# Power-of-two scales per 1024 rows of V in a masked-softmax kernel, made inside the first score loop

## The chip, the cores and the metric

One core of a Trainium2 chip. The metric is the device time of one execution in microseconds (us), median of the runs. The core's engines each run their own program in order and meet through semaphores: TensorE (PE), VectorE (DVE), ScalarE (ACT), GpSimd (POOL), and SyncE (SP), which issues the transfers.

## What is computed

```python
h = jnp.maximum(_layernorm(x, axis=-1), 0.0)                  # x: 6144 x 128, float32
anchor_adj = jnp.einsum('md,de,ne->mn', h, weight, input)     # 6144 x 6144
scores = jnp.where(adj > 0, anchor_adj, NEG_PAD)
atten = jax.nn.softmax(scores / 0.07, axis=1)
x = x + atten @ input
```

`input` is called V below. Float32 precision is reached with pairs of 16-bit numbers: a value is scaled by a power of two and split into a high part (its 16-bit rounding) and a low part (the remainder), and each product is three matmuls, high by high, high by low, low by high.

## The kernel before

**Tiling.** The rows of x go in 24 pairs of 128-row blocks. A pair `j` takes 24 steps; `G = 24 j + g` counts steps over the whole kernel, and the planner `at(G, first, every, count)` says which later work of which pair falls into step `G`. In step `g` TensorE makes 128 x 512 scores; two steps are a unit of 1024 columns, six units a block. `G` up to 11 is pair 0's first block, `G` 12 to 23 its second. Every engine has its own loop over `G`, and its program order is the order in which it is written.

**The start.** TensorE turns W and V (`transpose_v`, twelve halves of 512 rows; `copy_vt` on ScalarE takes them from the accumulation banks), and projects them to U = W V (`project_v`). VectorE takes the largest magnitude of each unit of V and then of all (`unit_of_v_max`, `v_max`), a matmul with ones adds it over the partitions (`add_magnitudes`), and seven small steps make one scale for U and one for V (`make_scales`). Then `split_ut(h)`: the high part on ScalarE, the low part (`ut_lo`) on VectorE, straight from the bank; the first two ahead of the loop, the others in steps 0 to 9, each after the scores of its step. V is split too (`split_v(u)`, `v_hi` on ScalarE from step 14 on, `v_lo` on VectorE a step later).

**The score loop.** `scores(j, g)` writes the bank of unit `n % 2`, so it waits for `masked_done` of the unit two before. VectorE makes the mask of a unit in place over the adjacency (`make_mask`, L690) and adds it to the scores while it takes their maximum (`add_mask`, L707), into a slot of `probs`. `row_max` gives ScalarE's `exponent` its bias. Half of the exponentials are turned by TensorE (`turn_tile`), split by ScalarE (`split_hi`, L534) and VectorE (`split_lo`, L727); half are split by ScalarE and GpSimd (`plane_hi`, `plane_lo`) and turned by a transfer. `multiply_tile` then multiplies by V. Turned V lies in slots 4 to 9 of `probs` in the beginning, V itself in slots 10 to 15, and a first mask and sum into one of those waits until what lies there is done with.

**The next pair's h.** VectorE's `row_stats` and `row_moments` in steps 4 and 5, GpSimd's `normalise` (six small steps, then two passes) in step 8, TensorE's `transpose_h` in step 18, ScalarE's `scale_h` in 19, GpSimd's `split_h` in 20. `scores(j, 0)` waits for it (`h_lo_done`).

## Time and profile before

| | us |
|---|---|
| median of 3 runs | 948.72 |
| the runs | 947.90, 948.79, 948.72 |
| profiled execution | 947.57 |
| its span | 945.7 |
| TensorE busy in the span | 913.4 (97%) |
| VectorE busy | 814.0 (86%) |
| ScalarE busy | 712.9 (75%) |
| GpSimd busy | 517.2 (55%) |
| TensorE's mean granted clock | 0.996 of the full one |

All times in the text are from the start of the span. A row of the timeline has its start, its duration, engine, line, operation, the tile written and those read, the shape, and in brackets how long the engine was idle before it and what ended that. "x2" joins instructions of one kind that follow each other. A busy share counts a stretch as busy from the first matmul's issue to the last one's end, so a busy TensorE is not one at its peak.

### The profile page before, as it was taken

How to read it: one execution, taken by the hardware profiler on the slowest of the kernel's cores; microseconds unless marked ns; L12 is line 12 of the kernel's file. 1: busy time of each engine (PE TensorE's matmuls, PEld its weight loads, DVE VectorE, ACT ScalarE, POOL GpSimd, SP SyncE). 2: the span in 40 equal slices, each digit the busy share in tenths (PEclk: the TensorE clock that was granted, in tenths of full speed). 3: DMA queues.
4: the chain of work that ended last, by engine and by line, in shares of the span. 5: the costliest groups of instructions: out<-in, count | busy, mean ns of one | idle time of the engine just before them, and what ended most of it. 6: DMA issues, size and time to landing. Idle time of an engine off the chain costs nothing. (4 is left out here: it accounts for less than half of the span.)

```text
span 945.7 us, 19245 instructions
## 1 busy us (share of the span) xinstructions
PE 913.4 (97%) x6507; PEld 663.1 (70%) x6507; DVE 814.0 (86%) x1523; ACT 712.9 (75%) x1544; POOL 517.2 (55%) x798
## 2 busy tenths in 40 slices
PE   4859999999999999999999999999999999999997
PEld 3326777777777777777777777777777777777776
DVE  4899889889988888898898988888888988998863
ACT  4457778777777877777877777877777877777786
POOL 1117656556566466565565565664665655656444
PEclk9999999999999999999999999999999999999999
DMA  9569999999999999999999999999999999999856
GB/s 309 193 229 234 262 264 250 251 251 247 278 264 253 267 267 280 256 264 267 263 285 274 275 252 266 268 249 279 269 260 269 243 277 242 276 252 272 160 102 114
DMA packets 328752, 237.24 MB, mean 251 GB/s; under 512 B 306256, under 2 KB 315600, under 8 KB 316368
## 3 DMA queue, kind: packets, MB, share of 16 engines
q1 hardware_dynamic: 328656, 236.04, 101.7%
q8 instruction: 51, 0.84, 0.4%
q14 instruction: 45, 0.37, 0.1%
HBM read 157.35 MB, written 3.15 MB: 170 GB/s over the span
## 5 line engine op out<-in xcount | busy, mean ns | idle before, releaser
L363 POOL TENSOR_TENSOR planes<-probs,planes 128x256 f16<-128x256 f32 x576 | 416.1, 744 | 362.1 <-ACT planes L545 362.1
L707 DVE CUSTOM_DVE_ANT_0 probs<-ps_scores,adj_in,s_unscale 128x1024 f32<-128x1024 f32 x288 | 368.4, 1279 | 18.5 <-issue 0.9
L553 ACT ACTIVATE probs<-probs,exp_bias 128x1024 f32<-128x1024 f32 x288 | 331.9, 1152 | 15.9 <-DVE exp_bias L721 15.9
L534 ACT CAST pt_hi<-ps_pt 128x512 f16<-128x512 f32 x288 | 167.9, 583 | 183.3 <-PE ps_pt L433 181.8
L727 DVE TENSOR_TENSOR pt_lo<-ps_pt,pt_hi 128x512 f16<-128x512 f32 x288 | 197.6, 686 | 86.3 <-ACT pt_hi L534 85.4
L417 PE MATMUL ps_scores<-ut_hi,h_hi 128*128 128x512 f16 x576 | 219.0, 380 | 17.4 <-DVE unit_max L707 12.5
L419 PE MATMUL ps_scores<-ut_hi,h_lo 128*128 128x512 f16 x576 | 219.0, 380 | 0.0
L418 PE MATMUL ps_scores<-ut_lo,h_hi 128*128 128x512 f16 x576 | 218.8, 380 | 0.0
L690 DVE TENSOR_SCALAR adj_in<-adj_in 128x1024 f32<-128x1024 int32 x288 | 216.2, 751 | 0.0
L545 ACT CAST planes<-probs 128x256 f16<-128x256 f32 x576 | 203.3, 404 | 0.1
L433 PEld LDWEIGHTS ps_pt<-ident,probs 128*128 128x128 f32 x1152 | 144.2, 141 | 53.4 <-issue 0.7
L433 PE MATMUL ps_pt<-ident,probs 128*128 128x128 f32 x1152 | 173.7, 274 | 0.0
L457 PE MATMUL ps_out<-pt_hi,v_hi 128*128 128x256 f16 x576 | 157.0, 273 | 1.8 <-DVE pt_lo L727 1.7
L457 PE MATMUL ps_out<-planes_t,v_hi 128*128 128x256 f16 x576 | 157.0, 273 | 0.0
L458 PE MATMUL ps_out<-planes_t,v_lo 128*128 128x256 f16 x576 | 157.0, 273 | 0.0
L459 PE MATMUL ps_out<-planes_t,v_hi 128*128 128x256 f16 x576 | 157.0, 273 | 0.0
L459 PE MATMUL ps_out<-pt_lo,v_hi 128*128 128x256 f16 x576 | 157.0, 273 | 0.0
L458 PE MATMUL ps_out<-pt_hi,v_lo 128*128 128x256 f16 x576 | 157.0, 273 | 0.0
L419 PEld LDWEIGHTS ps_scores<-ut_hi,h_lo 128*128 128x128 f16 x576 | 56.5, 98 | 68.3 <-issue 0.6
L417 PEld LDWEIGHTS ps_scores<-ut_hi,h_hi 128*128 128x128 f16 x576 | 56.4, 98 | 36.4 <-DVE unit_max L707 14.8
L457 PEld LDWEIGHTS ps_out<-pt_hi,v_hi 128*128 128x128 f16 x576 | 56.3, 98 | 22.8 <-DVE pt_lo L727 2.3
L458 PEld LDWEIGHTS ps_out<-pt_hi,v_lo 128*128 128x128 f16 x576 | 56.4, 98 | 21.0
(67 smaller groups left out, 667.9 us busy)
## 6 DMA issues: line engine op xcount, KB each, us to landing
adj_in<-adj SPq DMA_DIRECT2D x96, 1536.0 KB, 7.3
planes_t<-planes SPq DMA_TRANSPOSE x288, 6.5
x_in<-x SPq DMA_DIRECT2D x6, 512.0 KB, 4.0
probs<-v SPq DMA_DIRECT2D x6, 512.0 KB, 6.7
y<-out_sb SPq DMA_DIRECT2D x24, 128.0 KB, 3.0
w_sb<-w SPq DMA_DIRECT2D x1, 64.0 KB, 3.5
```

What stands on the lines that cost most here:

```text
L363: last = nc.gpsimd.tensor_tensor(planes[:, s, 1, :, b, :], p, planes[:, s, 0, :, b, :], ALU.subtract)
L417: nc.tensor.matmul(dst, h_hi[:, j % 2, rows_of], ut_hi[:, cols], start=True, stop=False)
L418: nc.tensor.matmul(dst, h_hi[:, j % 2, rows_of], ut_lo[:, cols], start=False, stop=False)
L419: last = nc.tensor.matmul(dst, h_lo[:, j % 2, rows_of], ut_hi[:, cols], start=False, stop=True)
L433: last = nc.tensor.transpose(ps_pt[:, t % 2, c, b, :], probs[:, slot[j, b, u], col:col + P], ident[:])
L457: nc.tensor.matmul(acc, v_hi[:, v], hi, start=(p == first_of[j] and c == 0), stop=False)
L458: nc.tensor.matmul(acc, v_lo[:, v], hi, start=False, stop=False)
L459: last = nc.tensor.matmul(acc, v_hi[:, v], lo, start=False, stop=(p == last_of[j] and c == CH_TILE - 1))
L545: nc.scalar.copy(planes[:, s, 0, :, b, :], p).then_inc(plane_hi_done, 1)
L553: nc.scalar.activation(piece, piece, ACT.Exp, bias=exp_bias[:, b:b + 1], scale=1.0, accum_out=unit_sum[:, b, u:u + 1]).then_inc(exp_done[b ...
L690: nc.vector.tensor_scalar(adj_in[:, s, t, :].bitcast(F32), adj_in[:, s, t, :], 0.0, MASKED, ALU.is_le, ALU.mult).then_inc(mask_ready, 1)
L707: nc.vector.tensor_tensor_reduce(out=probs[:, slot[j, b, u], :], in0=ps_scores[:, n % 2, :], in1=adj_in[:, n // ADJ_UNITS % ADJ_RING, n % ...
```

## The change

Each unit of V gets a scale of its own for U, made one unit ahead of the scores. The seven steps for all of V become five per unit (`scale_u`) and five later for V (`scale_v`). The bound's matmul is made per unit (`add_v_magnitudes`), into the bank of the unit's own scores, and so waits for `masked_done` of the unit two before. The first twelve steps are written out of the step loop on TensorE, ScalarE, VectorE and GpSimd, with turning, projecting and splitting of V in them. ScalarE makes the high part of U and a scaled copy in full precision (into `planes`, a ring of four), from which GpSimd takes the low part; V is scaled in place by ScalarE in one pass and rounded in a second, and GpSimd takes its low part in four passes of 128 x 256. GpSimd's order in pair 0 is: 24 passes for U, V 0, V 1, the next h, V 2, V 3, its low part, V 4, V 5. V lies in slots 12 to 17 (18 slots for 16). W and the first two blocks of x are loaded ahead of V, and the first six units of the adjacency one by one between those of V.

```diff
-PROB_SLOTS = 16
+PROB_SLOTS = 18
-    SPLIT_V = HALF + 2
+    SPLIT_V = {HALF: 0, HALF + 1: 1, HALF + 4: 2, HALF + 7: 3, HALF + 10: 4, HALF + 13: 5}
-    V_SLOT = 10
+    V_SLOT = 12
+    U_RING = 4
...
+            def ut_remainder(h):
+
+                pool.wait_ge(ut_full_done, h + 1)
+                pool.wait_ge(ut_hi_done, h + 1)
+                for c in range(0, BANK, TILE):
+                    cols = slice(h * BANK + c, h * BANK + c + TILE)
+                    last = nc.gpsimd.tensor_tensor(ut_lo[:, cols], u_full(h)[:, c:c + TILE], ut_hi[:, cols],
+                                                   ALU.subtract)
+                last.then_inc(ut_lo_done, 1)
+
+            def v_remainder(u):
+                pool.wait_ge(v_hi_done, u + 1)
+                for c in range(0, UNIT, TILE):
+                    cols = slice(u * UNIT + c, u * UNIT + c + TILE)
+                    last = nc.gpsimd.tensor_tensor(v_lo[:, cols], v_stage[:, cols], v_hi[:, cols], ALU.subtract)
+                last.then_inc(v_lo_done, 1)
...
-            for G in range(END):
+            for h in range(HALF):
+                ut_remainder(h)
+            for G in range(HALF, END):
                 j, g = divmod(G, STEPS)
+                if G in SPLIT_V:
+                    v_remainder(SPLIT_V[G])
...
-                if g == 8 and j < PAIRS - 1:
+                if g == (8 if j else HALF + 2) and j < PAIRS - 1:
                     normalise(j + 1)
...
+            def add_v_magnitudes(u):
+                pe.wait_ge(v_max_done, u + 1)
+                if u == 1:
+                    pe.wait_ge(scale_step, W_STEPS)
+                if u >= 2:
+                    pe.wait_ge(masked_done, u - 1)
+                nc.tensor.matmul(ps_bound(u), ones[:], magnitude[:, u:u + 1], start=True, stop=True
+                                 ).then_inc(v_bound_ready, 1)
...
+            for u in range(UNITS):
+                project_v(2 * u)
+                if u >= 1:
+                    add_v_magnitudes(u)
+                for h in (2 * u, 2 * u + 1):
+                    if h > 2 * u:
+                        project_v(h)
+                    if h + 2 < HALF:
+                        transpose_v(h + 2)
+                    if h >= 2:
+                        scores(0, h - 2)
+            scores(0, HALF - 2)
+            scores(0, HALF - 1)
+            for G in range(HALF, END):
...
+                act.wait_ge(scale_step, W_STEPS + U_STEPS * u + 4)
+                nc.scalar.activation(ut_hi[:, cols], ps_ut(h), ACT.Copy, scale=u_scale[:, u:u + 1]
                                      ).then_inc(ut_hi_done, 1)
+                if h >= U_RING:
+                    act.wait_ge(ut_lo_done, h - U_RING + 1)
+                nc.scalar.activation(u_full(h), ps_ut(h), ACT.Copy, scale=u_scale[:, u:u + 1]
+                                     ).then_inc(ut_full_done, 1)
...
+                nc.scalar.activation(v_stage[:, cols], v_stage[:, cols], ACT.Copy, scale=v_scale[:, 0:1]
+                                     ).then_inc(v_scaled, 1)
+                act.wait_ge(v_scaled, u + 1)
+                nc.scalar.copy(v_hi[:, cols], v_stage[:, cols]).then_inc(v_hi_done, 1)
...
+            for u in range(1, UNITS):
+                scale_u(u)
+                if u + 1 < UNITS:
+                    unit_of_v_max(u + 1)
+                else:
+                    scale_v()
+                make_mask(u - 1)
+                add_mask(0, 0, u - 1)
+            make_mask(UNITS - 1)
+            add_mask(0, 0, UNITS - 1)
+            row_max(0, 0)
+            for G in range(HALF, END):
...
-                if g == 4 and j + 1 < PAIRS:
+                if g == (4 if j else HALF + 1) and j + 1 < PAIRS:
                     row_stats(j + 1)
```

TensorE before, in steps 7 and 8: the scores of a step, then a projection (`ps_out` holds projected V, the turned V lies in `probs`).

```order
L417 MATMUL ps_scores<-ut_hi,h_hi 128x512 [waits ut_lo_done]
L418 MATMUL ps_scores<-ut_lo,h_hi 128x512
L419 MATMUL ps_scores<-ut_hi,h_lo 128x512
L403 MATMUL ps_out<-probs,w_t 128x512 [waits ut_lo_done,vt_copied]
L417 MATMUL ps_scores<-ut_hi,h_hi 128x512 [waits masked_done,ut_lo_done]
```

TensorE after, one unit of the loop from the first projection on, up to the next one's bound (L536).

```order
L463 MATMUL ps_out<-probs,w_t 128x512 [waits ut_hi_done,ut_full_done,vt_copied]
L536 MATMUL ps_scores<-magnitude,ones 128x1 [waits masked_done,v_max_done]
L552 MATMUL ps_pt<-ident,probs 128x128 [waits vt_copied,v_loaded4]
L552 MATMUL ps_pt<-ident,probs 128x128 x3
L477 MATMUL ps_scores<-ut_hi,h_hi 128x512 [waits masked_done,ut_lo_done]
...
L463 MATMUL ps_out<-probs,w_t 128x512 [waits ut_hi_done,ut_full_done,vt_copied]
L552 MATMUL ps_pt<-ident,probs 128x128 [waits vt_copied]
L552 MATMUL ps_pt<-ident,probs 128x128 x3
L477 MATMUL ps_scores<-ut_hi,h_hi 128x512 [waits ut_lo_done]
...
L536 MATMUL ps_scores<-magnitude,ones 128x1 [waits masked_done,v_max_done]
```

The turning of V moved into the unit, and a bound's matmul stands ahead of each unit's scores that waits for a finished mask and sum.

GpSimd before, from the first h to the first plane: nothing but the next h.

```order
L354 TENSOR_TENSOR h_lo<-h_full,h_hi 128x256 [waits h_scaled,rstd_step]
L334 TENSOR_SCALAR variance<-moments 128x2 [waits moments_done]
...
L348 TENSOR_SCALAR h_norm<-x_in,moments,rstd 128x128 [waits ht_ready,rstd_step]
L348 TENSOR_SCALAR h_norm<-x_in,moments,rstd 128x128
L354 TENSOR_TENSOR h_lo<-h_full,h_hi 128x256 [waits h_scaled]
L363 TENSOR_TENSOR planes<-probs,planes 128x2x128 [waits plane_hi_done] x8
```

GpSimd after, from the last remainder of U on.

```order
L400 TENSOR_TENSOR ut_lo<-planes,ut_hi 128x256
L408 TENSOR_TENSOR v_lo<-probs,v_hi 128x256 [waits v_hi_done]
L408 TENSOR_TENSOR v_lo<-probs,v_hi 128x256 x3
...
L371 TENSOR_SCALAR variance<-moments 128x2 [waits moments_done]
...
L385 TENSOR_SCALAR h_norm<-x_in,moments,rstd 128x128
L408 TENSOR_TENSOR v_lo<-probs,v_hi 128x256 [waits v_hi_done]
...
L391 TENSOR_TENSOR h_lo<-h_full,h_hi 128x256 [waits h_scaled]
```

Two V remainders (eight passes) now stand ahead of the normalisation, and two more ahead of h's low part.

## Rows read from the trace of the kernel before

**Rows 1.** The page's totals: busy time, share of the span, instructions of each engine.

```profile
PE 913.4 (97%) x6507; PEld 663.1 (70%) x6507; DVE 814.0 (86%) x1523; ACT 712.9 (75%) x1544; POOL 517.2 (55%) x798
```

**Rows 2.** TensorE's waits from 82 to 945 us: total, times, longest.

```profile
PE ps_out L457 <- DVE pt_lo L727: 1.7, 5, 0.5
```

**Rows 3.** Busy time by stretch: us, engines (instructions), clock, DMA share, GB/s.

```profile
22.70:44.00 21.30, 19.50 (x59) 7.38 (x60) 17.77 (x32) 7.91 (x11) 3.86 (x8) 0.93 0.55 221
44.00:62.00 18.00, 9.94 (x43) 3.49 (x40) 17.14 (x25) 9.34 (x13) 0.67 (x1) 1.00 0.56 204
62.00:82.00 20.00, 15.53 (x86) 9.52 (x87) 19.08 (x36) 14.71 (x31) 13.46 (x20) 0.91 0.73 212
```

**Rows 4.** Timeline of the start, to the first score matmul.

```profile
8.40 2.50 DVE L639 TENSOR_REDUCE v_unit_max<-probs 128x1 f32<-128x1024 f32 x2
...
8.83 4.89 PE L482 MATMUL ps_pt<-ident,probs 128*128 128x128 f32 x24
...
11.24 1.22 DVE L639 TENSOR_REDUCE v_unit_max<-probs 128x1 f32<-128x1024 f32 x1 [0.33 <-DMA probs<-v]
...
22.78 0.58 PE L417 MATMUL ps_scores<-ut_hi,h_hi 128*128 128x512 f16 x1 [3.18 <-DVE ut_lo L675]
```

**Rows 5.** Timeline: the marks of the sum, at steps 12, 13, 25, 28, 29, 33.

```profile
43.47 0.38 PE L417 MATMUL ps_scores<-ut_hi,h_hi 128*128 128x512 f16 x1
...
44.11 0.38 PE L417 MATMUL ps_scores<-ut_hi,h_hi 128*128 128x512 f16 x1
...
64.84 1.28 DVE L707 CUSTOM_DVE_ANT_0 probs<-ps_scores,adj_in,s_unscale 128x1024 f32<-128x1024 f32 x1
...
68.11 0.58 ACT L534 CAST pt_hi<-ps_pt 128x512 f16<-128x512 f32 x1 [1.38 <-PE ps_pt L433]
...
72.07 1.28 DVE L707 CUSTOM_DVE_ANT_0 probs<-ps_scores,adj_in,s_unscale 128x1024 f32<-128x1024 f32 x1
...
77.67 1.27 DVE L707 CUSTOM_DVE_ANT_0 probs<-ps_scores,adj_in,s_unscale 128x1024 f32<-128x1024 f32 x1
```

**Rows 6.** Timeline: copies, high parts, sums, a projection, a mask, high parts of V.

```profile
14.57 1.10 ACT L569 COPY probs<-ps_pt 128x512 f32<-128x512 f32 x2 [0.23 <-PE ps_pt L482]
...
21.07 1.26 ACT L576 ACTIVATE ut_hi<-ps_out,scale 128x512 f16<-128x512 f32 x2 [2.63 <-DVE s_unscale L669]
...
27.31 1.27 DVE L707 CUSTOM_DVE_ANT_0 probs<-ps_scores,adj_in,s_unscale 128x1024 f32<-128x1024 f32 x1
...
28.10 1.02 PE L403 MATMUL ps_out<-probs,w_t 128*128 128x512 f32 x2
...
29.17 0.68 DVE L690 TENSOR_SCALAR adj_in<-adj_in 128x1024 f32<-128x1024 int32 x1
...
30.55 1.28 DVE L707 CUSTOM_DVE_ANT_0 probs<-ps_scores,adj_in,s_unscale 128x1024 f32<-128x1024 f32 x1
...
51.32 2.19 ACT L581 ACTIVATE v_hi<-probs,scale 128x1024 f16<-128x1024 f32 x2
```

**Rows 7.** GpSimd: timeline rows with a mask beside them, the passes' spread and mean.

```profile
34.39 0.23 POOL L334 TENSOR_SCALAR variance<-moments 128x2 f32<-128x2 f32 x1 [23.84 <-DVE moments L627]
...
37.17 1.59 POOL L348 TENSOR_SCALAR h_norm<-x_in,moments,rstd 128x128 f32<-128x128 f32 x2
...
66.50 2.44 POOL L363 TENSOR_TENSOR planes<-probs,planes 128x256 f16<-128x256 f32 x2 [0.45 <-ACT planes L545]
...
67.25 1.17 DVE L690 TENSOR_SCALAR adj_in<-adj_in 128x1024 f32<-128x1024 int32 x1
...
L363 POOL TENSOR_TENSOR planes<-probs,planes x576: 662/672/1355, 64.8 to 936.5; 128x256 f16<-128x256 f32 x192
```

**Rows 8.** Timeline of TensorE around step 28.

```profile
66.19 0.39 PE L417 MATMUL ps_scores<-ut_hi,h_hi 128*128 128x512 f16 x1 [2.13 <-DVE unit_max L707]
...
67.87 0.63 PE L417 MATMUL ps_scores<-ut_hi,h_hi 128*128 128x512 f16 x1
```

**Rows 9.** TensorE in one single us: busy, granted clock, DMA share, GB/s.

```profile
23.00:24.00 1.00, 1.00 (x3) 0.50 0.99 418
```

More of the change, by code:

```diff
@@ L616, in row_stats @@
             def row_stats(j):
-                dve.wait_ge(x_loaded, 16 * (j // X_PAIRS + 1))
+                if j == 0:
+                    dve.wait_ge(first_x_loaded, 16)
+                else:
+                    dve.wait_ge(x_loaded, 16 * (j // X_PAIRS + 1))
                 for b in range(2):
@@ L656, in step, with scale_v @@
+            def scale_v():
+                taken = [W_STEPS + U_STEPS * UNITS]
                 def step(ins):
@@ L688, in make_mask @@
                 s = k % ADJ_RING
-                dve.wait_ge(adj_loaded[s], 16 * (k // ADJ_RING + 1))
+                if n < UNITS:
+                    dve.wait_ge(first_adj_loaded[n], 16)
+                else:
+                    loads = k // ADJ_RING + (1 if s >= UNITS // ADJ_UNITS else 0)
+                    dve.wait_ge(adj_loaded[s], 16 * loads)
                 nc.vector.tensor_scalar(adj_in[:, s, t, :].bitcast(F32), adj_in[:, s, t, :], 0.0, MASKED,
@@ L760, in _ @@
                     make_mask(G // 2)
-                if g == 4 and j + 1 < PAIRS:
+                if g == (4 if j else HALF + 1) and j + 1 < PAIRS:
                     row_stats(j + 1)
-                if g == 5 and j + 1 < PAIRS:
+                if g == (5 if j else HALF + 2) and j + 1 < PAIRS:
                     row_moments(j + 1)
```

194 lines of the change are left out of this document (108 added, 86 removed).

## The prediction

> **What bounds the kernel now.** I read the page's totals first, then the waits of TensorE, then the same engines by stretch, and only then single instructions. TensorE is busy 97% of the span [rows 1]. The waits after 82 us show that this is a real bound: in 863 us the largest group of its waits is 1.7 us [rows 2]. From 82 us on the kernel is one dense stream of matmuls, the change touches none of them, and the other engines have room. So a change before that point is worth exactly the distance by which it shifts the start of the dense stream. The stretches before it are another matter [rows 3]: between 22.7 and 44 VectorE is busy 17.8 of 21.3 us, between 44 and 62 17.1 of 18.0 us while TensorE works 9.9, and between 62 and 82 19.1 of 20. VectorE sets the pace there, after a start in which all 6144 rows of V must be loaded, turned and measured before the first score at 22.78 [rows 4]. The whole sum is therefore made on three marks of the profile before: step 12 (the first score matmul after the six first units) starts at 43.47, VectorE begins the mask and sum of unit 12 at 64.84, and that of unit 16 at 77.67 [rows 5].
>
> **Part 1: the start and the first six units.** The first score no longer waits for the whole V. Unit 0 of V lands between 7.8 (11.24 less two spacings of 1.7) and 8.4 [rows 4]; I take 8.1, since its load is issued at the same place. TensorE then turns two halves at the low clock, 4.89 / 6 = 0.8 each, VectorE takes the unit's maximum (1.2), the bound's matmul takes 0.3, h is normalised and turned, and the first projection ends near 12.4 at the low clock (1.7 instead of 0.9). ScalarE then does per half of V a high part, a full-precision part and a copy of the turned V: 0.63 + 0.63 + 0.55 = 1.8 [rows 6]. Two halves bring us to the bound of unit 1, at 15.5: its projection waits for the second copy at 14.35, then 0.85 and 0.3.
>
> From there one unit is a loop. TensorE's program after the bound of unit u: turn V (0.43, half of the 0.8 at the low clock), scores (0.65, from 43.47 to 44.11 [rows 5]), project (0.86, its 1.02 less the drain [rows 6]), turn V (0.43), scores (0.65), 3.0 in all, 3.2 with the drain of the last. VectorE's, beside it: five small operations in 0.9, maximum of the next unit 1.2, mask 0.7, so 2.8, which is hidden. Then the mask's sum (1.25 with its accumulator [rows 6]), and only then may the next bound be made (0.3 to 0.35 with the hand-overs), since it is written into the bank that the sum has just read. **The loop is 3.2 + 1.25 + 0.35 = 4.8.** ScalarE (3.7) and GpSimd (four passes of 0.74, 3.0) fit inside it. The bounds come at 15.5, 20.3 and so on to 34.7 for unit 5. From that one the last high and full parts end 3.5 later, GpSimd's two remainders 1.55 after that, and the last two score groups end at 5.7: step 12 starts at 40.4. **Before: 43.47; 3.1 gained.** Before, a unit took 3.24 (27.31 to 30.55 [rows 6]); the loop is 1.6 slower, and what is gained is that it begins 7 us earlier. Of the 12 x 0.75 = 9.0 us of remainders that leave VectorE nothing else arrives.
>
> **Part 2: steps 12 to 25.** VectorE loses 6 x 1.28 = 7.7 us of V remainders: a unit could take 0.7 + 1.25, some 2.0, instead of 3.22. But TensorE's transposition of the next h, at step 18, waits for GpSimd's normalisation, and that is now behind two V remainders; step 24 waits for the low part of h, behind two more. Before, GpSimd stood idle there (23.84 before the deviation [rows 7]). ScalarE scales V 0 at 38.3 and makes its high part by 40.5 (two passes of 1.1 where there was one [rows 6]). A pass of GpSimd on 128x256 is 0.662 at best, 0.672 at the median, 1.355 at worst [rows 7]; I take 0.74, nearest to the median, as a few passes meet a mask. Two remainders are 8 x 0.74 = 6.0: 46.5. Deviation and normalisation took 34.39 to 38.76, 4.4: 50.9. VectorE has finished units 6, 7 and 8 by 48.9 and waits. TensorE has idled 3.3 us then, and after 3.2 us before 22.78 the clock granted was 0.50 of the full one, 1.2 GHz [rows 4, 9]; so step 19 takes 1.3, and unit 9 is masked at 53.6, units 10 and 11 at 56.0 and 57.9. Row maximum: 58.3. On GpSimd 6.0 for V 2 and 3 and 0.67 for h end at 57.6, when TensorE is free as well, so the second wait costs next to nothing at this price. Unit 12 begins at 59.1. **Before: 64.84; 5.7 gained so far.** With passes of 0.66 the wait at step 18 ends 0.7 sooner. With passes of 1.0, step 24 comes 16 x 0.26 = 4.1 later, at 61.7, unit 12 at 63.1, and 1.7 are gained.
>
> The Trainium skill speaks against this part: its page "SBUF — State Buffer", section "Who interferes with whom", says that VectorE in a two-port mode and GpSimd exclude each other for a whole instruction. The trace agrees: a mask took 1.17 instead of 0.68 beside two passes that took 2.44 instead of 1.30 [rows 7]. What that can cost at most is the slower rival below, priced from those rows.
>
> **Part 3: steps 25 to 36.** ScalarE gets the second pass over V 5 after the first exponential of the second rows. From the bias at 58.3: exponential 1.2, two passes 2.2, high plane 0.7, exponential 1.2, high plane 0.7: the first high part of a turned tile begins at 64.4, where before it was 68.11. VectorE's remainder of it ends at 65.7, the next one waits for ScalarE (exponential, then 0.58) to 66.9, and unit 14 begins at 67.5 instead of 72.07 [rows 5]. 4.6 are left of the gain. TensorE idles twice here, some 2 us each. Before, an idle of 2.13 was followed by matmuls of 0.63 instead of 0.39 (67.87 against 66.19: the low clock [rows 8]), for which nobody waited. If that comes at step 32, the tile's transposition and product are 1.6 later and VectorE waits for them: 3.0 are left. If the clock stays, 4.6. I see nothing that decides between the two and take 3.8.
>
> **Edits at nothing.** The split loads: 512 KB of the adjacency at the 221 GB/s of a whole stretch [rows 3] take 2.4, so V comes at most 4.1 apart instead of 1.7. From 9.8 that brings V 5 at 26, and it is wanted at 31; each adjacency unit is there by then too. If the spacing were 6, V 5 would come at 34 and the cost would be some 3. The slots (18 for 16) move only which buffer is taken; nothing waits for one after 82 [rows 2]. Six bound matmuls more on TensorE are in the loop.
>
> **The sum.** Span before 945.7, its execution 947.57, so 1.9 lie around it; the median of the runs is 948.72, 1.15 above that execution. The gain of 3.8 is subtracted from the median: **944.9**, a span of some 941.9.
>
> **Rivals.** (a) *GpSimd becomes the chain, and the kernel is slower.* If every pass costs 1.22, as in the pair 2.44 [rows 7], step 12 is at 41.4, and step 24 comes at 41.5 + 16 x 1.22 + 4.4 + 0.7 = 66.1; unit 12 begins at 67.6, 2.8 later than before: 951.5. For it speaks that masks are 2 us apart, denser than later. Against it: the median pass is 0.67, and a mask covers a third of the time. It decides from 1.1 a pass (40.5 + 16 x 1.11 + 5.1 + 1.4 = 64.8). (b) *Half of that*, passes of 1.0: 1.7 gained at unit 12, and ScalarE has caught up by then: 947.0, no change that a measurement can tell. (c) *The low clock in the loop.* Then its 3.0 are 6.0 and a unit is 7.9, five of them 15 more: 961. It needs idles like those of 3.2 or 2.1; in the loop TensorE idles less than 1 in 4.8, and with such gaps it kept its clock from 26 to 44 before. (d) *A quicker loop*: if the hand-overs are half as long as taken, V 0 is there at 7.8, passes are 0.66 and the clock stays, 1 + 0.7 + 0.8 more: 942.4. (e) *The change does not do what it says*: the order shows the remainders on GpSimd and the bounds in the loop, so this is out, but for the first score, which might wait for something else in the start: 2 us more would leave 1.8.
>
> **How the numbers follow.** Forecast (between 3.0 and 4.6 gained, with 1 either way for the loop, of which 0.2 a round is 1.0) 0.60; (d) 0.15; (b) and (e) 0.15; (a) 0.06; (c) and anything else that is slower 0.04. Range 941.8 to 947.6: it leaves out (a), (c) and half of (b)'s tail, 0.1 in all, and a little below. A difference of 0.2%, 1.9 us, is about what a measurement of this kernel can tell from none: faster (below 946.8) 0.78, same 0.14, slower 0.08.
>
> **What the profile after would show.** First score near 16 and step 12 at 40.4; units 0 to 5 masked 4.8 apart, with TensorE's wait for the sum ahead of each small bound matmul; one idle of 3 us on TensorE at the transposition of h, released by GpSimd; VectorE's mask of unit 12 at 59; the first high part at 64.4, unit 16 at 73 to 75; nothing changed after. I am wrong if the units are 5.5 apart (then some hand-over or ScalarE is in the loop), if GpSimd's V passes are over 1.0, or if a wait appears in the dense stream.

## The result, and the profile after

The changed kernel takes 943.95 us (median of 5 runs, 942.45 to 944.38) where the kernel before, timed beside it on the same chip, took 948.79 (5 runs). The ratio is 0.9946, 95% interval 0.9932 to 0.9961: 4.8 us faster. The forecast of 944.9 was 0.95 too high, and the time lies inside its range.

One caution for reading the traces: the profiled execution of after is its slowest (944.38, span 942.4), that of before was faster than all its timed runs (947.57, span 945.7). So the two spans differ by 3.3 only, and single marks between the traces are good to 1 to 2 us: in the seven kernels that share the start and the loop of after (after itself and runs 1, 2, 3, 6, 8 and 11), unit 0 is masked between 16.44 and 17.29. Unit 5 lies between 39.50 and 41.18: runs 1, 2 and 11 move VectorE's statistics to that place too, and in the trace of run 1 alone the clock did not fall at the end of the first block.

The page's totals answer to [rows 1]: TensorE has 12 records of small matmuls more (six bounds, two records each), VectorE has lost 10 us of work, and GpSimd and ScalarE have gained 34 and 12.

```profile
PE 916.2 (97%) x6519; PEld 665.6 (71%) x6519; DVE 803.7 (85%) x1533; ACT 724.8 (77%) x1562; POOL 551.7 (59%) x846
```

Busy time by stretch, the same three stretches and columns as [rows 3]:

```profile
22.70:44.00 21.30, 16.58 (x67) 7.82 (x67) 15.21 (x42) 15.12 (x24) 14.41 (x22) 0.92 0.60 233
44.00:62.00 18.00, 13.00 (x45) 4.79 (x44) 14.18 (x25) 11.96 (x18) 15.12 (x23) 0.81 0.63 234
62.00:82.00 20.00, 16.05 (x108) 10.73 (x107) 17.46 (x33) 16.82 (x37) 18.35 (x28) 1.00 0.85 200
```

VectorE was busy 17.8, 17.1 and 19.1 us of them; now it is 15.2, 14.2 and 17.5. No engine is full in any of the stretches. What sets the pace is no longer the work of one engine but work of several in turn, with hand-overs between them. The main waits of the first 80 us show where (total, times, longest):

```profile
DVE probs L810 <- PE ps_scores L479: 7.6, 7, 3.0
...
PE ps_scores L477 <- DVE unit_max L810: 4.8, 6, 1.9
...
PE ps_scores L477 <- POOL ut_lo L400: 2.9, 2, 2.0
PE ps_out L448 <- POOL h_norm L385: 2.7, 1, 2.7
...
PE ps_scores L536 <- DVE unit_max L810: 2.5, 4, 0.6
```

The timeline of the start and the loop. L745 is the maximum over a unit of V, L536 the bound's matmuls, L754 the first small operation on the bound, L810 the mask's sum (before: L707), L477 the first matmul of a score group (before: L417).

```profile
5.98 1.22 DVE L745 TENSOR_REDUCE magnitude<-probs 128x1 f32<-128x1024 f32 x1 [0.79 <-DMA probs<-v]
...
14.27 0.22 DVE L754 TENSOR_SCALAR u_bound<-ps_scores,w_bound 128x1 f32<-128x1 f32 x1 [4.12 <-PE ps_scores L536]
...
14.49 0.38 PE L477 MATMUL ps_scores<-ut_hi,h_hi 128*128 128x512 f16 x1
...
22.20 1.28 DVE L810 CUSTOM_DVE_ANT_0 probs<-ps_scores,adj_in,s_unscale 128x1024 f32<-128x1024 f32 x1 [0.57 <-PE ps_scores L479]
...
23.64 0.35 PE L536 MATMUL ps_scores<-magnitude,ones 128*128 128x1 f32 x2 [0.62 <-DVE unit_max L810]
...
24.10 0.22 DVE L754 TENSOR_SCALAR u_bound<-ps_scores,w_bound 128x1 f32<-128x1 f32 x1 [0.61 <-PE ps_scores L536]
...
24.87 0.69 ACT L659 ACTIVATE ut_hi<-ps_out,u_scale 128x512 f16<-128x512 f32 x1 [1.53 <-DVE s_unscale L762]
...
27.12 1.28 DVE L810 CUSTOM_DVE_ANT_0 probs<-ps_scores,adj_in,s_unscale 128x1024 f32<-128x1024 f32 x1 [0.57 <-PE ps_scores L479]
```

One round reads: sum of unit 1 at 22.20 (1.28), bound matmul at 23.64 after a wait for that sum, then turning, scores and projection on TensorE without a gap, and the sum of unit 2 at 27.12, as soon as its scores are there. That is 4.92 a unit: TensorE and VectorE wait for each other in turn. The high part of U at 24.87 belongs to unit 3 and is needed only in the next round.

The timeline of the rest: the end of the first block, the second h, and the marks of the sum.

```profile
37.97 0.39 PE L477 MATMUL ps_scores<-ut_hi,h_hi 128*128 128x512 f16 x1 [1.97 <-POOL ut_lo L400]
...
39.68 0.61 PE L477 MATMUL ps_scores<-ut_hi,h_hi 128*128 128x512 f16 x1 [0.89 <-POOL ut_lo L400]
39.74 5.52 POOL L408 TENSOR_TENSOR v_lo<-probs,v_hi 128x256 f16<-128x256 f32 x8
...
40.93 0.63 PE L477 MATMUL ps_scores<-ut_hi,h_hi 128*128 128x512 f16 x1
...
46.05 0.23 POOL L371 TENSOR_SCALAR variance<-moments 128x2 f32<-128x2 f32 x1 [0.79 <-DVE moments L722]
...
50.85 0.69 PE L448 MATMUL ps_out<-ident,h_norm 128*128 128x128 f32 x2 [2.75 <-POOL h_norm L385]
51.33 0.63 PE L477 MATMUL ps_scores<-ut_hi,h_hi 128*128 128x512 f16 x1
...
56.26 0.67 POOL L391 TENSOR_TENSOR h_lo<-h_full,h_hi 128x256 f16<-128x256 f32 x1
...
60.03 1.28 DVE L810 CUSTOM_DVE_ANT_0 probs<-ps_scores,adj_in,s_unscale 128x1024 f32<-128x1024 f32 x1
...
64.95 0.57 ACT L614 CAST pt_hi<-ps_pt 128x512 f16<-128x512 f32 x1
...
69.12 0.39 PE L477 MATMUL ps_scores<-ut_hi,h_hi 128*128 128x512 f16 x1 [1.91 <-DVE unit_max L810]
...
73.38 1.28 DVE L810 CUSTOM_DVE_ANT_0 probs<-ps_scores,adj_in,s_unscale 128x1024 f32<-128x1024 f32 x1
```

Matmuls of 0.61 to 0.63 where 0.38 is usual are the low clock: from 39.68, and again from 50.85 to 56.4. The marks against those of [rows 5]:

| mark | before | forecast | after | gained, forecast | gained |
|---|---|---|---|---|---|
| step 12, score matmul | 43.47 | 40.4 | 40.93 | 3.1 | 2.5 |
| unit 12, mask's sum | 64.84 | 59.1 | 60.03 | 5.7 | 4.8 |
| first high part of a turned tile | 68.11 | 64.4 | 64.95 | 3.7 | 3.2 |
| unit 14 | 72.07 | 67.5 | 67.78 | 4.6 | 4.3 |
| unit 16 | 77.67 | 73 to 75 | 73.38 | 3.8 | 4.3 |

The shift is 4.29 at unit 16 and 4.28 at the last one, 287; at single units between them it is 3.98 to 4.64. The dense stream is otherwise as before, but TensorE has one new wait at the very end. The waits of TensorE after 82, and the place:

```profile
PE ps_out L517 <- DVE pt_lo L831: 1.7, 5, 0.5
...
PE ps_out L517 <- DMA planes_t<-planes: 0.8, 1, 0.8
```

```profile
937.78 0.28 PE L517 MATMUL ps_out<-planes_t,v_hi 128*128 128x256 f16 x1 [0.84 <-DMA planes_t<-planes]
```

4.3 less 0.84 is 3.5, and the spans differ by 3.3. The first group is that of [rows 2], unchanged. The last transfer of planes takes longer from its issue to its landing (issues of the DMA view, with the median us at the end of the row). Before, from 938 to 943.5:

```profile
planes_t<-planes SPq DMA_TRANSPOSE x1, 3.1
```

After, from 933.8 to 939.3, with one row of the queues:

```profile
q8 instruction: 1, 0.02, 1.1%
...
planes_t<-planes SPq DMA_TRANSPOSE x1, 4.7
```

An instruction fetch lies beside it, which lies elsewhere in before.

### The profile page after: what moved, and what is told of

It reads as the page before. It is cut to its first block and busy times, and to the rows that moved or that the text cites. A ratio compares the mean times of both kernels' runs of the same rounds, so it can differ in the third digit from the quotient of the medians.

```text
span 942.4 us, 19391 instructions
## 1 busy us (share of the span) xinstructions
PE 916.2 (97%) x6519; PEld 665.6 (71%) x6519; DVE 803.7 (85%) x1533; ACT 724.8 (77%) x1562; POOL 551.7 (59%) x846
## 5 line engine op out<-in xcount | busy, mean ns | idle before, releaser
L417 POOL TENSOR_TENSOR planes<-probs,planes 128x256 f16<-128x256 f32 x576 | 415.2, 743 | 344.6 <-ACT planes L627 344.6
L810 DVE CUSTOM_DVE_ANT_0 probs<-ps_scores,adj_in,s_unscale 128x1024 f32<-128x1024 f32 x288 | 368.6, 1280 | 24.8 <-PE ps_scores L479 7.6
L477 PE MATMUL ps_scores<-ut_hi,h_hi 128*128 128x512 f16 x576 | 220.3, 382 | 7.7 <-DVE unit_max L810 4.8
L518 PEld LDWEIGHTS ps_out<-pt_hi,v_lo 128*128 128x128 f16 x576 | 56.4, 98 | 21.0
L518 PEld LDWEIGHTS ps_out<-planes_t,v_lo 128*128 128x128 f16 x576 | 56.4, 98 | 20.9
```

The costliest lines, as they stand in the source:

```text
L417: last = nc.gpsimd.tensor_tensor(planes[:, s, 1, :, b, :], p, planes[:, s, 0, :, b, :], ALU.subtract)
L477: nc.tensor.matmul(dst, h_hi[:, j % 2, rows_of], ut_hi[:, cols], start=True, stop=False)
L518: nc.tensor.matmul(acc, v_lo[:, v], hi, start=False, stop=False)
L810: nc.vector.tensor_tensor_reduce(out=probs[:, slot[j, b, u], :], in0=ps_scores[:, n % 2, :], in1=adj_in[:, n // ADJ_UNITS % ADJ_RING, n % ...
```

## The experiments

Each edit is made on the changed kernel, and each run is timed beside the kernel before. Two marks of each trace serve as a common scale: unit 5, where the first block ends, and unit 16, whose shift against after is still there at unit 287, within 0.1, in every trace but that of run 8. The difference of the two does not contain the scatter of the start, but it does contain what the clock did: at step 32 it fell in the traces of runs 9 and 11 and not in that of after, which makes 1.5 to 1.7 of their last column. The ratios hold to 0.0012 to 0.0015 in most rows, over 1 us, and the kernel before was at 948.15 to 948.54 beside runs 1 to 12 and at 948.79 beside after, so a difference of 1 us between two medians of the table is not clear of noise.

| kernel | median us | ratio to before, 95% | unit 5 | unit 16 | 5 to 16 |
|---|---|---|---|---|---|
| before | 948.79 | | 43.91 | 77.67 | 33.76 |
| after | 943.95 | 0.9946 [0.9932, 0.9961] | 41.18 | 73.38 | 32.20 |
| 1 moments early | 943.73 | 0.9948 [0.9936, 0.9961] | 39.50 | 71.28 | 31.78 |
| 2 normalisation first | 942.82 | 0.9942 [0.9929, 0.9956] | 40.49 | 72.32 | 31.83 |
| 3 V 5 two steps earlier | 942.44 | 0.9935 [0.9923, 0.9947] | 40.74 | 71.35 | 30.61 |
| 4 bound a unit ahead | 939.76 | 0.9911 [0.9897, 0.9924] | 36.24 | 68.77 | 32.53 |
| 5 all four | 938.21 | 0.9883 [0.9865, 0.9902] | 34.93 | 67.16 | 32.23 |
| 6 V remainders on VectorE | 946.46 | 0.9974 [0.9962, 0.9986] | 40.33 | 75.58 | 35.25 |
| 7 U remainders on VectorE | 945.00 | 0.9965 [0.9952, 0.9978] | 41.23 | 73.79 | 32.56 |
| 8 V passes doubled | 955.44 | 1.0065 [1.004, 1.009] | 40.59 | 81.94 | 41.35 |
| 9 first x whole | 945.96 | 0.9970 [0.9959, 0.9982] | 41.26 | 74.90 | 33.64 |
| 10 adjacency behind V | 944.45 | 0.9961 [0.9949, 0.9974] | 41.06 | 72.07 | 31.01 |
| 11 normalisation and h's low part first | 941.51 | 0.9926 [0.9912, 0.9940] | 40.31 | 71.63 | 31.32 |
| 12 all of 5, and h's low part first | 934.07 | 0.9850 [0.9837, 0.9864] | 35.29 | 63.28 | 27.99 |

**1. Is the wait at step 18 that for V's remainders, or for the moments?** The profile after shows GpSimd waiting 0.79 for the moments. They are computed earlier here.

```diff
+            row_stats(1)
+            row_moments(1)
             make_mask(UNITS - 1)
...
-                if g == (4 if j else HALF + 1) and j + 1 < PAIRS:
+                if j and g == 4 and j + 1 < PAIRS:
                     row_stats(j + 1)
-                if g == (5 if j else HALF + 2) and j + 1 < PAIRS:
+                if j and g == 5 and j + 1 < PAIRS:
                     row_moments(j + 1)
```

> The changed kernel, with VectorE's statistics and moments of the next h moved from steps 13 and 14 to just ahead of the mask of unit 5, where VectorE idles 2.08 us; GpSimd's order unchanged. In the changed kernel's trace GpSimd finishes V 0 and V 1 at 45.26, then waits 0.79 us for the moments, and h is normalised at 50.8. Theory A (the prediction's: the V remainders are what holds the normalisation up): GpSimd starts the deviation at 45.3 instead of 46.05, so step 18's transposition comes 0.8 us earlier and the kernel is 0.8 us faster, 943.1. Theory B (the moments themselves hold it up, since they were moved nine steps later than before): the wait of some 3 us at the transposition falls by clearly more than 1 us. Rival C (the wait is covered and costs nothing): 943.95.

GpSimd's wait is gone, and TensorE waits as long as before. The timeline:

```profile
45.20 0.23 POOL L371 TENSOR_SCALAR variance<-moments 128x2 f32<-128x2 f32 x1
...
50.02 0.44 PE L448 MATMUL ps_out<-ident,h_norm 128*128 128x128 f32 x2 [3.13 <-POOL h_norm L385]
```

0.2 by the median is not to be told from nothing, and from unit 5 to unit 9 it takes 11.64 where after takes 11.68. The trace's 2.1 at unit 16 are nearly all there at unit 5 already, where this execution had no low clock. Part of the 0.79 went into the passes themselves: the eight took 5.98 here and 5.52 in after, 0.46 more, which is what one more pass that meets a mask costs (1.12 instead of 0.67). So the two causes end within a microsecond of each other, and taking away this one alone is worth nothing that these runs can show.

**2. The normalisation ahead of V's remainders**, on top of 1.

```diff
                 ut_remainder(h)
+            normalise(1)
             for G in range(HALF, END):
...
-                if g == (8 if j else HALF + 2) and j < PAIRS - 1:
+                if j and g == 8 and j < PAIRS - 1:
                     normalise(j + 1)
```

> As e1_moments_early, and GpSimd normalises the next h ahead of the remainders of V 0 and V 1. Deviation and normalisation take 4.4 us from 39.7, so h is normalised at 44.1, and step 18 (at 47.3) waits no more. Theory A: TensorE's 2.75 us idle at the transposition goes, with it the stretch at the low clock from 50.85 to 56.4; unit 9 is masked from 50.0 instead of 52.86, unit 11 from 54.0 instead of 57.62; the low part of h comes at 56 and unit 12 begins at 57.4 instead of 60.03. ScalarE's chain from the bias on starts 3.5 us earlier: 3 to 3.5 us faster, 940.5 to 941. Rival C (the stall is covered by GpSimd's chain to the low part of h, which stays as long): not more than 1 us faster, 943.

The wait at step 18 is gone, and the next one appears, at step 24. Waits and timeline:

```profile
PE ps_scores L478 <- POOL h_lo L391: 4.7, 1, 4.7
```

```profile
43.67 12.35 POOL L408 TENSOR_TENSOR v_lo<-probs,v_hi 128x256 f16<-128x256 f32 x16
55.98 1.21 POOL L391 TENSOR_TENSOR h_lo<-h_full,h_hi 128x256 f16<-128x256 f32 x1
```

VectorE sums unit 9 3.2 earlier than in after and unit 12 at the same time: GpSimd's 16 passes, not the normalisation, are the chain, and h's low part stands behind all of them. By the median 1.1 is gained, which is at the edge of the noise; the trace has 1.06 at unit 16.

**3. V 5 scaled two steps earlier**, so that ScalarE has it behind it before the second rows' exponentials.

```diff
-    SPLIT_V = {HALF: 0, HALF + 1: 1, HALF + 4: 2, HALF + 7: 3, HALF + 10: 4, HALF + 13: 5}
+    SPLIT_V = {HALF: 0, HALF + 1: 1, HALF + 4: 2, HALF + 7: 3, HALF + 10: 4, HALF + 11: 5}
```

> The changed kernel, with the scaling and splitting of V 5 at step 23 instead of 25, so that ScalarE does it ahead of the first exponential of the second rows, in the 3.84 us in which it waits for the bias. Theory A (ScalarE's two passes over V 5 stand in the chain from the bias to the first high part): the first high part of a turned tile starts 2.1 us earlier (62.9 instead of 64.95), unit 14 begins at 65.7 instead of 67.78, and the kernel is 2.0 us faster, 941.9. Rival C (TensorE or VectorE would be as late anyway): within 0.3 us of 943.95.

The first high part of a turned tile starts at 62.55 instead of 64.95, unit 16 at 71.35, and from unit 5 to unit 16 it takes 1.6 less. The median says 1.5. ScalarE's two passes over V 5 were on the path, as part 3 of the prediction had them. (By the ratios, whose intervals overlap, it would be 1.0.)

**4. The bound made a whole unit ahead**, so that the bound matmul needs the sum of the unit before last.

```diff
                 if u >= 2:
-                    pe.wait_ge(masked_done, u - 1)
+                    pe.wait_ge(scale_step, W_STEPS + U_STEPS * (u - 2) + 2)
+                if u >= 4:
+                    pe.wait_ge(masked_done, u - 3)
 ...
+                if u + 2 < UNITS:
+                    unit_of_v_max(u + 2)
```

> The changed kernel, with each unit's bound made one unit earlier: its small matmul stands ahead of the scores of the same bank instead of behind the mask and sum, and VectorE's five steps run a unit ahead. Theory A (the loop is TensorE's path plus the mask's sum plus the bound, in a ring): the loop of 4.91 us loses TensorE's 0.62 us of waiting and the later part of the sum, becomes TensorE-bound at 4.3, and step 12 starts 2.5 to 3 us earlier; 2.5 us faster in the end, 941.5. Rival C (the low-part chain through ScalarE and GpSimd sets the loop): 4.9 stays, 943.95.

The timeline of the sums:

```profile
21.33 1.28 DVE L814 CUSTOM_DVE_ANT_0 probs<-ps_scores,adj_in,s_unscale 128x1024 f32<-128x1024 f32 x1
...
25.39 1.28 DVE L814 CUSTOM_DVE_ANT_0 probs<-ps_scores,adj_in,s_unscale 128x1024 f32<-128x1024 f32 x1
...
29.33 1.28 DVE L814 CUSTOM_DVE_ANT_0 probs<-ps_scores,adj_in,s_unscale 128x1024 f32<-128x1024 f32 x1 [1.41 <-PE ps_scores L479]
```

A unit takes 3.9 to 4.2 instead of 4.9 (the fourth, which has no V left to turn, 3.0), unit 5 comes 4.9 earlier and the kernel is 4.2 faster than after. The edit takes the sum, the bound and VectorE's five steps out of the round together. That chain was in the round, as the prediction's loop had it, and it was worth more than I expected of it.

**5. All four edits together.** The edits are those above.

> The edits of e1 to e4 together: moments early, h normalised ahead of the V remainders, V 5 split at step 23, bounds a unit ahead. Theory A: three stretches in a row, so the parts add: 2.5 + 3.3 + 1.5 = 7.3 us faster than the changed kernel, 936.7, 12 us below the kernel before. Rival C (GpSimd's chain from U's last remainder to the low part of h sets step 24 whatever comes ahead of it): the parts add up to 4 to 5 us only, 939 to 940.

5.7 faster than after, where 7.3 were expected. The timeline shows what is late next, and what it brings with it:

```profile
38.64 12.90 POOL L408 TENSOR_TENSOR v_lo<-probs,v_hi 128x256 f16<-128x256 f32 x16
...
52.22 0.61 PE L478 MATMUL ps_scores<-ut_hi,h_hi 128*128 128x512 f16 x1 [5.36 <-POOL h_lo L391]
```

**6. V's remainders back on VectorE**, as in before, the rest as in after.

```diff
-                if G in SPLIT_V:
-                    v_remainder(SPLIT_V[G])
...
+            def v_remainder(u):
+                cols = slice(u * UNIT, (u + 1) * UNIT)
+                dve.wait_ge(v_hi_done, u + 1)
+                nc.vector.tensor_tensor(v_lo[:, cols], v_stage[:, cols], v_hi[:, cols], ALU.subtract
+                                        ).then_inc(v_lo_done, 1)
...
+                if G - 1 in SPLIT_V:
+                    v_remainder(SPLIT_V[G - 1])
```

> One part undone: VectorE takes the low parts of V again, one step after ScalarE's high parts (128x1024, both inputs in the on-chip memory, about 1.2 us each); all else as changed. Theory A (VectorE has room in this stretch, in which it waits 3.0 us for step 18, and GpSimd is not what holds the normalisation, but the moments are): five passes of 1.28 = 6.4 less the 3.3 idle, unit 12 begins near 63.1 instead of 60.03, and the end is 3 us later, 947.0. Rival C (VectorE's time counts in full): 7.7 us later, 951.6. Rival D (GpSimd's remainders cost as much as VectorE's): 943.95.

2.5 slower than after by the median, 3.05 from unit 5 to unit 16. That is the worth of this part of the change, give or take 1. TensorE waits 3.5 for the normalised h here too, though GpSimd has no V remainder ahead of it: VectorE has a remainder of its own ahead of the moments (unit 5 to moments 5.5, in after 4.6), and GpSimd's normalisation takes 3.03 beside VectorE's remainders instead of 1.97.

**7. U's remainders on VectorE**, one scalar_tensor_tensor per half instead of ScalarE's full-precision part and GpSimd's two passes.

```diff
-            for h in range(HALF):
-                ut_remainder(h)
...
+                nc.vector.scalar_tensor_tensor(out=ut_lo[:, cols], in0=ps_ut(h), scalar=u_scale[:, h // 2:h // 2 + 1],
+                                               in1=ut_hi[:, cols], op0=ALU.mult, op1=ALU.subtract
...
+                split_ut(2 * u)
                 make_mask(u - 1)
+                split_ut(2 * u + 1)
                 add_mask(0, 0, u - 1)
```

> The other part undone: VectorE takes the low parts of U from the accumulation bank as before (0.75 us per half), ScalarE makes no full-precision copy, GpSimd does nothing in the first block. Theory A (the ring of the loop: VectorE's 2.9 us beside TensorE's 3.2 become 4.3 and are now the longer side): the loop is 5.8 instead of 4.91 us, five times, less 1.6 us that the last remainders end sooner: 3 us later, 947. Rival C (VectorE's 9 us count in full): 953. Rival D (the loop is TensorE's alone): 943.95 or 1.6 us less.

The round is 5.6 (unit 1 at 22.48, unit 2 at 28.06, unit 3 at 33.65), near what was expected, and yet unit 5 is at 41.23, where after has 41.18: without GpSimd's two passes at the end, the last unit follows 2.1 after the one before, where it follows 4.3 after it in after. By the median the kernel is 1.05 slower than after, where 3 were expected. That median hides two groups: six of its eleven executions took 944.3 to 945.0, the trace among them, and five took 946.3 to 947.8 at a lower mean clock (0.995 to 0.996, against 0.998 in five of the six). No trace shows what the five lost; the mean of all eleven, 945.7, and the ratio to before put the loss nearer 2 than 1. What the one trace does show is that two parts of the change that look independent pay for each other.

**8. Each V pass made twice**, the first into a spare buffer: the price of a pass, doubled. The extra passes are no part of the computation. As the spare buffer lies in `planes`, GpSimd also waits for its own last unit and ScalarE's later planes for all of V's remainders; the trace shows no wait of ScalarE for them.

```diff
+                    nc.gpsimd.tensor_tensor(spare[:, c:c + TILE], v_stage[:, cols], v_hi[:, cols], ALU.subtract)
                     last = nc.gpsimd.tensor_tensor(v_lo[:, cols], v_stage[:, cols], v_hi[:, cols], ALU.subtract)
```

> The changed kernel, with every pass of GpSimd over V made twice (the first of two into a spare buffer): 2.8 us more per unit of V. This prices the slower rival of the prediction, in which GpSimd's passes cost 1.22 us and more. Theory A (GpSimd's chain through step 18 and step 24): h is normalised at 55.5, the low part of h comes at 67.3 instead of 56.93, unit 12 begins at 68.8, 8.8 us later; ScalarE catches up a part, and the end is 6.5 to 8 us later, 950.5 to 952. Rival C (the passes are covered by other work): 944.

Waits, and two passes of the timeline, one alone and one that met a mask:

```profile
PE ps_out L453 <- POOL h_norm L387: 7.5, 1, 7.5
...
PE ps_scores L482 <- POOL h_lo L393: 7.0, 1, 7.0
```

```profile
41.65 0.67 POOL L412 TENSOR_TENSOR planes<-probs,v_hi 128x256 f16<-128x256 f32 x1
42.28 1.12 POOL L413 TENSOR_TENSOR v_lo<-probs,v_hi 128x256 f16<-128x256 f32 x1
```

A pair of passes took 1.49 from start to start (39.14 to 51.03 for eight), 0.80 more than one in after (eight in 5.52, 0.69 each); unit 12 starts at 70.07, 10.0 later, and the kernel is slower than before. It was expected 6.5 to 8 slower than after and is 11.5 slower by the median. Its one trace has 8.6 of that at unit 16 and 9.8 from unit 78 on: TensorE waits once more for a sum and once for a turned plane. The trace is of the fastest of four executions, two at 953.9 and 954.3 and two at 956.6 and 957.0, and what the other two lost I can't place. From the two traces, a microsecond more per pass costs 10.0 / 0.80 = 12.5 at unit 12, so the 4.8 gained there would be lost from 0.69 + 4.8 / 12.5 = 1.1 us a pass. This is a straight line through two points, and it gives the price from which the slower rival was said to decide.

**9. The first x loaded whole**, as in before: the split load undone.

```diff
+            sp.dma_start(x_in[:, 0], x.rearrange("(t p b) d -> t p b d", p=P, b=X_BLOCKS)[0]
+                         ).then_inc(x_loaded, 16)
             sp.dma_start(w_sb[:], weight).then_inc(w_loaded, 16)
-            load_first_x()
...
-            load_rest_of_first_x()
```

> The changed kernel, with the first 512 KB of x loaded whole and ahead of W, as before, instead of its first 128 KB behind W. In the changed kernel V 0 lands at 5.98, 2.1 us earlier than the prediction took it. Theory A (V 0 came early because less was loaded ahead of it, and the start passes on one for one): V 0 lands near 8 and the end is 2 us later, 946.0. Rival C (V 0 is early for another reason, or the start has slack): 944 to 944.5.

V 0 is measured at 7.94 instead of 5.98, but unit 0 is masked only 0.7 later (18.02 against after's 17.29, which is the latest of the seven kernels with its start; the others have 16.44 to 17.05). At unit 5 0.1 is left of it, and unit 12 comes 0.2 before after's, since in this trace the clock stayed full at the end of the first block and fell later at step 18. So the 2.0 by the median can't be read as the worth of the load, and the trace of this execution has one other candidate, at step 32:

```profile
68.97 0.47 PE L477 MATMUL ps_scores<-ut_hi,h_hi 128*128 128x512 f16 x1 [1.91 <-DVE unit_max L810]
...
70.94 0.42 PE L517 MATMUL ps_out<-pt_hi,v_hi 128*128 128x256 f16 x1
```

The clock falls after the same idle of 1.91 that left it at full speed in after, and unit 16 comes 1.5 later. The prediction gave 1.6 for this. That it happened in the other runs of this kernel too is not shown.

**10. The first adjacency units behind all of V**, the interleaving undone.

```diff
             for u in range(1, UNITS):
                 load_v(u)
-                load_first_adj(u - 1)
-            load_first_adj(UNITS - 1)
+            for u in range(UNITS):
+                load_first_adj(u)
```

> The changed kernel, with the six single units of the adjacency loaded behind all of V instead of between its units. Theory A: V lands 1.7 us apart up to 16.3, the first unit of the adjacency 1.2 to 2 us after it, so the mask of unit 0 (16.04 in the changed kernel) waits 1.5 to 2 us once, of which 0.6 is covered by VectorE's idle there: 1 us later, 945.0. Rival C (interleaving buys nothing): 943.95. Rival D (interleaving delays V and costs): faster by up to 1 us.

944.45 against 943.95: not to be told from no difference. Unit 0 is at 17.17 and unit 5 at 41.06, as in after. The order of these loads is not on the path. (From unit 5 to 16 its one trace is 1.2 shorter, which its median does not bear out. Of it, 0.9 is there at unit 9: in this trace the clock was still full for a microsecond after the wait at step 18, in that of after it was low at once.)

**11. The low part of h ahead of the remainders of V 2 and V 3**, on top of 2.

```diff
                 if G in SPLIT_V:
+                    if SPLIT_V[G] == 2:
+                        split_h(1)
                     v_remainder(SPLIT_V[G])
```

> As e2_norm_first, and GpSimd also takes the low part of the next h ahead of the remainders of V 2 and V 3. In e2 the 2.75 us at step 18 went, but TensorE then waited 4.7 us for the low part of h at step 24, behind sixteen passes over V (43.67 to 56.02). Theory (GpSimd's chain to the low part of h took the place of the wait that e2 removed): h's low part is there at 50.1, step 24 waits for the sum of unit 10 only, unit 12 begins near 56.5 instead of 60.02, the first high part of a turned tile is then ScalarE's own chain from the bias (56.10 + 5.8 = 61.9 instead of 63.88), and the kernel is 2 us faster than e2: 940.8. Rival (ScalarE's chain was already the later one in e2, or the later V remainders hold up the planes): 942.8 as e2.

The wait of 4.7 is gone, unit 12 is at 56.61 (3.4 before after's), and the kernel is 1.3 faster than 2 and 2.4 faster than after. V's remainders are now late themselves, and TensorE waits 1.2 for one of them, but that costs nothing: units 14 and 15 still come 3.4 and 3.5 before after's. At unit 16 only 1.75 are left, and what lies between is the low clock at step 32, as in run 9. The timeline has the transposition at that clock and ScalarE, which waits for it:

```profile
66.36 1.04 PE L496 MATMUL ps_pt<-ident,probs 128*128 128x128 f32 x4
...
67.44 0.58 ACT L617 CAST pt_hi<-ps_pt 128x512 f16<-128x512 f32 x1 [1.36 <-PE ps_pt L496]
```

Three of the five executions took 940.9 to 941.5, this one 942.43.

**12. The edits of 5 and this one.**

> As e5_all_four, and the low part of the next h ahead of the remainders of V 2 and V 3. In e5 TensorE waits 5.36 us for it at step 24 and then has the low clock for 5 us. Theory: the wait goes; unit 12 begins near 49 instead of 55.0, the first high part comes at 54 (from the bias at 50.45) instead of 58.71, and the end is 4 us earlier than e5: 934. Rival (the planes' low parts, behind V 2 to V 5 on GpSimd, are then late for step 37): 1 to 2 us faster only, 936.5.

934.07, ratio 0.985: 14 us faster than before and 9.9 faster than after (9 by the ratios), as expected. The stretches:

```profile
22.70:44.00 21.30, 17.53 (x76) 8.08 (x75) 18.46 (x42) 19.76 (x29) 17.59 (x27) 1.00 0.73 295
44.00:62.00 18.00, 12.88 (x70) 6.44 (x68) 17.11 (x31) 15.32 (x28) 18.00 (x24) 1.00 0.59 211
62.00:82.00 20.00, 19.35 (x139) 13.81 (x137) 18.52 (x31) 16.54 (x37) 17.26 (x27) 1.00 1.04 242
```

ScalarE is busy 19.8 of the first 21.3, GpSimd all 18.0 of the second stretch, TensorE 19.4 of 20 in the third, and the granted clock is full throughout: in each stretch one engine is now busy nearly all the time, where in after none was. Part of the 4.1 gained on run 5 is the low clock of 5 us that is gone; how much, no run tells.

## Why the prediction was right, and where it was not

**What bounds the kernel: right.** A shift at unit 16 reaches the end unchanged, 4.3 from there to unit 287. That the end gives none of it back was not quite so: 0.84 goes in a wait for the last turned plane, which I had not foreseen. A wait in the dense stream was one of the prediction's own signs of being wrong; this one lies at its last tile and leaves the shift up to there as it was. It stands in the traces of all twelve runs too (0.6 to 1.1), whatever their gain. In each an instruction fetch lies beside the last transfer of planes, which takes 4.4 to 4.9 instead of 3.1; in before there is neither. A longer program whose fetch falls on that place would explain it. That was not tried, and stays a guess.

**Part 1: the mechanism right, terms off in both directions.** V 0 was measured at 5.98, not 8.1, since the load ahead of it is smaller. Of those 2.1, 1.2 arrived: unit 1's bound came at 14.27 instead of 15.5, since the first two projections took 1.92 and 1.68 where I had one at 1.7. Run 9 puts 2 us of V 0 at 0.7 of unit 0. The loop was 4.92, forecast 4.8, its last round 5.34, and the bound of unit 5 came at 34.36, forecast 34.7. Run 4 showed that the chain through the sum and the bound was what held it. What failed is the end of the block: 6.6 from that bound to step 12 instead of 5.7. I had GpSimd's last two passes there (1.55); GpSimd's part ended 5.3 after the bound, where 5.05 was forecast. TensorE waited 1.97 and 0.89 for it and then worked at the low clock, so that the last score group took 1.25 instead of 0.65; I had not foreseen that at this place. So step 12 came at 40.93 and not 40.4. In the trace of run 1 the clock stayed full here.

**Part 2: the times right, one cause wrong.** "TensorE's transposition of the next h, at step 18, waits for GpSimd's normalisation, and that is now behind two V remainders" is the step that does not hold as it stands. The remainders of V 0 and V 1 ended at 45.26, not 46.5: they began 0.8 earlier (39.74) and took 5.52, not 6.0. Then GpSimd waited for the moments until 46.05. Deviation and normalisation then took 4.75, not 4.4. The normalised h came at 50.8, forecast 50.9, because these errors cancelled: that part of the agreement is luck. I had not asked when VectorE makes the moments. Run 1 shows that both ends lie within a microsecond, run 2 that the same stretch of GpSimd then delays h's low part. A pass lasted 0.767 at the mean, forecast 0.74; as neighbours overlap in the record, the 24 took 17.6, 0.73 each. All V passes of after, smallest, median, largest in ns:

```profile
L408 POOL TENSOR_TENSOR v_lo<-probs,v_hi x24: 664/672/1202, 39.7 to 65.1; 128x256 f16<-128x256 f32 x24
```

Unit 12 still came at 60.03 and not 59.1. The sum of unit 9 ended 0.5 later than forecast, at 54.1: the transposition itself, 0.48 at the low clock, stands ahead of step 19's scores and was not in the sum. The clock stayed low until 56.4, and by unit 11 another 0.4 was lost.

The rule of the Trainium skill ("SBUF — State Buffer", "Who interferes with whom"), by which the two engines exclude each other for a whole instruction, is borne out by single rows: passes of 0.67 and of 1.1 to 1.2, nothing between but one of 0.94 in run 8, and masks of 0.83 to 1.12 where 0.68 is usual. But it costs 0.1 a pass at the mean, as only some passes meet a mask.

**Part 3: right, and its open question stays open.** The first high part came at 64.95 (64.4), unit 14 at 67.78 (67.5). I took the middle, 3.8, between a low clock at step 32 and none. In after the clock stayed, in runs 9 and 11 it fell after the same idle of 1.91 and cost 1.5 to 1.7. Nothing in the trace of before could have told which. One reading of that trace was wrong: "for which nobody waited" does not hold for the low clock there, since ScalarE's first high part waited 1.38 for the transpositions that ran at it [rows 5]; but VectorE was busy without a gap until unit 14, so unit 14 was not late for it.

**Edits at nothing: right**, as far as tried. V 5's maximum waits for no transfer, and run 10 shows no cost of the order of the loads.

**The sum** was 3.8 against 4.8 by the medians. Against it stand the spans, which differ by 3.3, and the shift of 4.3. The forecast was made from before's profiled execution, which had run 1.2 below its median, and the gain between medians can hold up to a microsecond that no single pair of traces shows.

**The rivals.** (a) needed 1.1 us a pass; run 8 confirms the mechanism and, by a straight line, the point, and the passes were at 0.73 to 0.77. (b) fell with the same number. (c) the low clock in the loop did not occur: the loop's matmuls keep 0.38. Its time was added up 1 too high, since 15 more than 944.9 is 960 and not 961. (d) was nearest among them; V 0 at 5.98 and the clock at full speed in part 3 went its way, the loop and the end of the block did not. (e) fell: all remainders are on GpSimd. What each part is worth: V's remainders off VectorE 2.5 (run 6), U's 1 to 2 (run 7), the order of the adjacency nothing (run 10). The split load of x has 2.0 by the median (run 9), but its trace gives no more than 0.7 at unit 0 and nothing at unit 12, so what it is worth stays open. The power per unit of V, which lets the first scores start at 14.49 instead of 22.78, was not undone by itself, so its share of the gain is argued and not shown.

## What to carry to other kernels

A step that reads what the step before it has just produced makes a loop in which no engine is full, since each waits for the other; making it one unit ahead of time was worth 4.2 us here, nearly as much as the whole change. When work moves to an idle engine that runs in a fixed order, list what stands behind it: the remainders moved were worth 2.5 and 1 to 2 us, and the two short steps that others wait for, the normalisation and the low part of h, belonged in front of them. Where two waits end together, removing one shows nothing (run 1), and what lies behind them shows only as they are removed one after the other (runs 2 and 11). And where a clock falls in one execution and not in the next, a difference of 1.5 us between two traces has to be looked up in the clock before it is given another cause.

## What the runs showed of the hardware

- **What the clock does after an idle of 1.9 to 3 us is not settled by the idle's length.** After 1.91 at step 32, the same place in the program, it stayed full in the traces of after and of runs 1, 4, 7 and 10 and fell in those of 9 and 11. After the wait at step 18 it was low at once in after (2.75), but only 0.7 to 1.2 us later in runs 1, 9 (3.13 both) and 10 (2.74). After 5.36 (run 5) it was low at once. In the trace of run 12, where TensorE idles no more than 1.1 at a time from 10 us to the dense stream, the granted clock is 1.00 over the whole span. The fall at step 32 was worth 1.5 us in run 9 and 1.7 in run 11.
- **The first projections were slow at a granted clock that reads full.** They took 1.92 and 1.68 us, where those of the loop take 1.02, and the granted clock of after is given as 1.00 from 5 to 16 us. In before a projection at a granted clock of 0.50 took 1.87 (at 24.01). Whether the record misses the low clock in the beginning or something else slows the matmuls there, no run tells.
- **How long an issue holds SyncE depended on the loads around it.** A V load of 512 KB held its queue for 0.43 to 0.65 in after, where six in a row took 9.36 in before, 1.56 each. The timeline of SyncE in after, and that of before:

```profile
6.05 0.43 SPq L296 DMA_DIRECT2D probs<-v  x1
6.52 3.57 SPq L291 DMA_DIRECT2D adj_in<-adj  x1
```

```profile
1.64 9.36 SPq L263 DMA_DIRECT2D probs<-v  x6
```

  The time is not gone: the adjacency's issue behind it now holds the queue, for up to 3.57. With V's six loads in a row again (run 10) they took 7.75, 1.29 each.
- **V 0 was there 4.3 us after the start of its issue**, with W and a small load of x ahead of it, and 2 us later with the whole first x ahead of it (run 9).
